# Two layers with attention: two PSUM rings, row-tiled scores, and GpSimd clearing the causal probabilities

### What does this kernel compute?

```python
# stage 1 (plain): scores from x and a weight for each head
att = softmax(einsum('bhte,bhse->bhts', einsum('bhtd,hde->bhte', x_h, w_att_val), x_h) / sqrt(8))
x = x + (einsum('bhts,bhsd->bhtd', att, vx) heads joined) @ out_w.T + out_b
# stage 2 (causal): latent keys and values, rotary embedding
scores = where(tril, einsum('bhqd,bhkd->bhqk', rope(q), rope(k)) / sqrt(8), -inf)
x = x + (einsum('bhqk,bhkd->bhqd', softmax(scores), v) heads joined) @ Wo.T
x = x + moe(rmsnorm(x))            # 4 experts, the best one for each token
# stage 3 (plain): q and k normalised, softmax(q k / sqrt(8)) v, projection, residual
# then 8 experts with a capacity of 1280 tokens each
```

### What does the change do?

The two heads of a pair, which shared the 96 rows of one contraction, go to rows 0 to 47 and 64 to 111 (with two rows for the maximum behind each), and each score matmul works on one head. The key stack loses its zero-padded second copy. PSUM becomes two rings of two slots with two banks each: one for the first pass and the tail (turned values, projection), one for the second pass, the values, the turned maxima and the turned heads. One reduce takes all maxima of a pair of heads; the tail (turning, division) runs once for a sequence and no longer for each half. The split of the maxima moves from VectorE to GpSimd. In the causal stage the second pass has no mask products: GpSimd sets the probabilities above the diagonal to zero after the exponential, and the values wait for that. In the setup the key stack is filled with ones, and four selects on it go.

```diff
-ROWS = 6 * 2 * HD
+ROWS = 6 * HD
+HALF = P // 2
...
-        ps_s = [ps(f"s{t}", [P, 512]) for t in range(2)]
-        ps_st = [ps(f"st{t}", [P, 2, 512]) for t in range(2)]
-        ps_u = ps("u", [P, 512])
-        ps_m = ps("m", [P, 512])
+        max_ring = [ps(f"max{i}", [P, 2, 512]) for i in range(2)]
+        exp_ring = [ps(f"exp{i}", [P, 2, 512]) for i in range(2)]
...
+        def max_place(k, p):
+            return (0, 1, 1, 0)[p] if k % 2 == 0 else (1, 0, 1, 1)[p]
...
-            def scores1(j, k, p, tiles=range(TT)):
+            def scores1(j, k, p):
...
+                place = max_ring[max_place(k, p)]
+                for t in range(TT):
+                    for x in range(2):
+                        rows = slice(HALF * x, HALF * x + ROWS)
+                        q = qst[rows, k, p, t * P:(t + 1) * P]
+                        if causal:
+                            out = place[:, x, 0:P] if t == 0 else place[:, x, P:P + T]
+                            nc.tensor.matmul(out, q, kst[rows, k, p, 0:(t + 1) * P], start=t == 0, stop=False)
+                        else:
+                            i = nc.tensor.matmul(place[:, x, t * T:(t + 1) * T], q, kst[rows, k, p, :],
+                                                 start=True, stop=True)
+                if causal:
+                    for x in range(2):
+                        out = place[:, x, :].rearrange("p (t c) -> p t c", t=2)[:, :, 0:P]
+                        i = nc.tensor.matmul(out, m.ident16[:, :], m.mask_qk[:, :, :], start=False, stop=True)
+                i.then_inc(s_ready, 1)
...
+            def scores2(j, k, p):
...
+                elif p == 1:
+                    pe.wait_ge(exp_done, n)
...
+                else:
+                    pe.wait_ge(exp_done, n)
+                place = exp_ring[(0, 0, 1, 1)[p]]
                 for kt in range(TT):
-                    q0 = P if causal and kt else 0
-                    c0 = T * kt
-                    key = kst[0:ROWS + 4, k, x, p, kt * P:(kt + 1) * P]
-                    out = ps_st[p % 2][:, x, c0:c0 + T - q0]
-                    i = nc.tensor.matmul(out, key, qst[0:ROWS + 4, k, p, q0:T], start=True, stop=not causal)
-                    if causal:
-                        i = nc.tensor.matmul(out[:, 0:P], m.ident16[:, :], m.mask_kq[:, :], start=False, stop=True)
+                    for x in range(2):
+                        q0 = P if causal and kt else 0
+                        rows = slice(HALF * x, HALF * x + ROWS + 2)
+                        key = kst[rows, k, p, kt * P:(kt + 1) * P]
+                        out = place[:, x, T * kt:T * kt + T - q0]
+                        i = nc.tensor.matmul(out, key, qst[rows, k, p, q0:T], start=True, stop=True)
+                i.then_inc(st_ready, 1)
...
-                pe.wait_ge(exp_done, u * UP + 2 * qd + 2)
+                pe.wait_ge(masked if causal else exp_done, u * UP + 2 * qd + 2)
...
+                next_scores(0)
+                if here:
+                    scores2(j, k, 0)
+                if behind:
+                    values(jj, kk, 1)
+                if has_unit(j, k, 1):
+                    turn_max(j + (k + 1) // RING, (k + 1) % RING)
+                if has_output(j, k):
+                    turn_heads(j, k)
+                next_scores(1)
+                if here:
+                    scores2(j, k, 1)
+                if has_normalize(j, k):
+                    turn_values(j, k)
+                next_scores(2)
+                if here:
+                    scores2(j, k, 2)
+                    values(j, k, 0)
+                if has_output(j, k):
+                    output(j, k)
+                next_scores(3)
+                if here:
+                    scores2(j, k, 3)
...
+                scores = max_ring[max_place(k, p)][:, :, 0:(3 * P if causal else 2 * T)]\
+                    .rearrange("p x (t c) -> p x t c", c=P if causal else T)
+                nc.vector.tensor_reduce(neg[:, k % 2, :, :, p].rearrange("p t x -> p x t"), scores,
+                                        AX.X, ALU.max, negate=True).then_inc(s_read, 1)
...
+        @block.gpsimd
...
+            def clear_later(j, k, p):
+                pool.wait_ge(exp_done, (j * RING + k) * UP + p + 1)
+                diagonal = prob[:, p, :, :].rearrange("p x (t c) -> p (x t) c", c=T)[:, :, 0:P]
+                nc.gpsimd.tensor_tensor(gate[:, p:p + 1], m.prior[:, 0:1], m.prior[:, 0:1], ALU.add)
+                nc.gpsimd.affine_select(out=diagonal, in_=diagonal, compare_op=ALU.is_ge, fill=0.0, base=0,
+                                        pattern=[[0, 2 * TT], [1, P]], channel_multiplier=-1).then_inc(masked, 1)
...
-                for x_ in range(2):
-                    for r in range(2):
-                        part = m.kst[:, :, x_, :, :].rearrange("p k q t -> p k (q t)")
-                        n += 1
-                        p.affine_select(out=part, in_=part, compare_op=ALU.not_equal, fill=1.0,
-                                        base=-(ROWS + 2 * x_ + r), pattern=[[0, 4], [0, UP * T]],
-                                        channel_multiplier=1).then_inc(made, 1)
```

More of the change, by code:

```diff
@@ L629, in attend @@
         vst = sb("vst", [P, RING, TT, H // 2, VW])
-        neg = sb("neg", [P, 2, TT, 2, UP])
+        neg = sb("neg", [P, 2, 3 if causal else TT, 2, UP])
+        nil = sb("nil", [P, TT * 2 * UP])
         msp = sb("msp", [P, 2, TT, 2, 2, UP], bf16)
         mrow = sb("mrow", [2 * 2 * UP, 2, T], bf16)
-        prob = sb("prob", [P, UP, 2, SW])
-        usb = sb("usb", [P, 2, T])
-        rec = sb("rec", [P, TT * H // 2])
+        prob = sb("prob", [P, UP, 2, TT * T])
+        gate = sb("gate", [P, UP])
+        usb = sb("usb", [P, QUAD, T])
+        rec = sb("rec", [P, TT, H])
         o = sb("o", [P, TT, D])
@@ L654, in attend @@
         proj_ready, added = sem("proj_ready"), sem("added")
[L655 to L656 removed]
+        masked = sem("masked")
+        STACK_DMAS, MROW_DMAS = 5, 2
         clears = m.serial == 1
@@ L685, in has_unit, with has_normalize, has_output @@
             return not isinstance(j, int) or 0 <= j * RING + k + ahead < UNITS
+        def has_normalize(j, k):
+            return k % 2 == 0 and past(j * RING + k)
+        def has_output(j, k):
+            return k % 2 == 1 and past(j * RING + k - 2)
+        def max_place(k, p):
+            return (0, 1, 1, 0)[p] if k % 2 == 0 else (1, 0, 1, 1)[p]
         @block.sync
@@ L693, in load @@
                 b, p0 = j * 2 + k // 2, UP * (k % 2)
-                rows = m.qk_dram[bass.ds(b, 1), 0:6, :, :, p0:p0 + UP, :].rearrange("o r d x p t -> (o r d x) p t")
-                sp.dma_start(qst[0:ROWS, k, :, :], rows).then_inc(stack_in[k], 16)
                 for x in range(2):
-                    rows = m.qk_dram[bass.ds(b, 1), 6:12, :, x, p0:p0 + UP, :].rearrange("o r d p t -> (o r d) p t")
-                    sp.dma_start(kst[x:ROWS:2, k, x, :, :], rows).then_inc(stack_in[k], 16)
+                    for st, r0 in ((qst, 0), (kst, 6)):
+                        rows = m.qk_dram[bass.ds(b, 1), r0:r0 + 6, :, x, p0:p0 + UP, :]\
+                            .rearrange("o r d p t -> (o r d) p t")
+                        sp.dma_start(st[HALF * x:HALF * x + ROWS, k, :, :], rows).then_inc(stack_in[k], 16)
                 h0 = (H // 2) * (k % 2)
@@ L735, in _ @@
                 sp.wait_ge(emptied, 16 * (UNITS // RING))
-        def pass1_columns(t):
-            return P if causal and t == 0 else T
         @block.tensor
         def _(pe):
-            def scores1(j, k, p, tiles=range(TT)):
+            def scores1(j, k, p):
                 u = j * RING + k
-                if p == 0 and 0 in tiles:
+                if p == 0:
                     pe.wait_ge(stack_in[k], (j + 1) * (STACK_DMAS * 16))
[L747 to L754, removed]
-                    if causal:
-                        i = nc.tensor.matmul(out[:, :, c - P:c], m.ident16[:, :], m.mask_qk[:, :, :],
-                                             start=False, stop=True)
-                    i.then_inc(s_ready, 1)
+                place = max_ring[max_place(k, p)]
[14 more added lines that the diff above has]
+                i.then_inc(s_ready, 1)
@@ new lines, in place_for_scores1 @@
+            def place_for_scores1(j, k, p):
+                s, u = j * RING + k, (j * RING + k) + 2
+                if k % 2 == 0:
+                    if p == 0 and has_output(*((j, k - 1) if k else (j - 1, RING - 1))):
+                        pe.wait_ge(added, j * 2 + k // 2 - 1)
+                    elif p == 0:
+                        if past(u * UP - 2):
+                            pe.wait_ge(s_read, u * UP - 2)
+                    elif p == 1:
+                        if past(u * UP):
+                            pe.wait_ge(s_read, u * UP)
+                    elif p == 2:
+                        pe.wait_ge(s_read, u * UP + 2)
+                    elif has_normalize(j, k):
```

(142 more changed lines are left out.)

137 lines of the change are left out of this document (56 added, 81 removed).

### What does the profiler show before the change?

How to read it: one execution, slowest core, us unless ns; L and a number is a source line. 1 busy time by engine, 2 the same in 40 slices (tenths; PEclk the granted TensorE clock), 3 DMA queues, 4 the chain that set the end, 5 groups by cost and what they waited for, 6 DMA issues and landing times. The chain is left out here.

```text
span 2627.5 us, 58228 instructions
## 1 busy us (share of the span) xinstructions
PE 2133.5 (81%) x17196; PEld 1388.9 (53%) x17196; DVE 1716.2 (65%) x4341; ACT 1353.8 (52%) x2447; POOL 526.5 (20%) x592
## 2 busy tenths in 40 slices
PE   3759999997569799999994179466699999973697
PEld 2425555554457477777764168333255555553586
DVE  6558888886956477777754123499688888855132
ACT  2537777775323255555551034277477777751243
POOL 7510000000433100000003725233000000017354
PEclk9569999998955599999995589778699999975799
DMA  5842223221434322222211267466422222222342
GB/s 166 261 142 96 89 89 96 92 86 60 131 107 139 105 66 64 63 63 65 65 45 49 101 201 237 119 186 199 119 67 65 70 67 67 70 85 96 107 127 57
DMA packets 347350, 274.46 MB, mean 104 GB/s; under 512 B 83635, under 2 KB 296527, under 8 KB 347264
## 3 DMA queue, kind: packets, MB, share of 16 engines
q1 hardware_dynamic: 335936, 248.39, 31.7%
q0 software_dynamic: 11328, 25.04, 2.7%
HBM read 142.03 MB, written 132.47 MB: 104 GB/s over the span
## 5 line engine op out<-in xcount | busy, mean ns | idle before, releaser
L883 DVE TENSOR_REDUCE plain_neg<-plain_s 128x2 f32<-128x512 f32 x1024 | 672.9, 682 | 151.8 <-PE plain_s L754 137.0
L972 ACT ACTIVATE plain_prob<-plain_st 128x1024 f32<-128x1024 f32 x512 | 524.2, 1024 | 236.5 <-PE plain_st L787 231.7
L754 PE MATMUL plain_s<-kept_kst,kept_qst 96*128 96x512 bf16 x1024 | 402.9, 394 | 44.8 <-DMA plain_vst<-v_rows 38.5
L787 PE MATMUL plain_st<-kept_qst,kept_kst 100*128 100x256 bf16 x2048 | 393.2, 274 | 4.4 <-DMA kept_qst<-plain_mrow 4.0
L883 DVE TENSOR_REDUCE causal_neg<-causal_s 128x2 f32<-128x256 f32 (+1 forms) x512 | 284.1, 556 | 145.7 <-PE causal_s L756 139.3
L972 ACT ACTIVATE causal_prob<-causal_st 128x768 f32<-128x768 f32 x256 | 207.7, 811 | 196.9 <-PE causal_st L789 196.9
L806 PE MATMUL plain_u<-plain_prob,plain_vst 128*9 128x256 f32 x4096 | 270.8, 382 | 2.5 <-ACT plain_prob L972 2.3
L787 PEld LDWEIGHTS plain_st<-kept_qst,kept_kst 100*128 100x128 bf16 x2048 | 192.9, 99 | 147.4 <-issue 27.2
L754 PEld LDWEIGHTS plain_s<-kept_kst,kept_qst 96*128 96x128 bf16 x1024 | 99.1, 97 | 199.1 <-DVE plain_neg L883 116.3
L787 PE MATMUL causal_st<-kept_qst,kept_kst 100*128 100x256 bf16 (+1 forms) x1024 | 199.7, 247 | 2.0 <-DMA kept_qst<-causal_mrow 1.9
L754 PE MATMUL causal_s<-kept_kst,kept_qst 96*128 96x256 bf16 (+1 forms) x512 | 172.2, 336 | 15.3 <-DMA causal_vst<-v_rows 12.8
(11 more groups left out here) (306 smaller groups left out, 4030.4 us busy)
## 6 DMA issues: line engine op xcount, KB each, us to landing
kept_qst<-qk_stacks SPq DMA_DIRECT2D x192, 192.0 KB, 2.4
kept_kst<-qk_stacks SPq DMA_DIRECT2D x384, 96.0 KB, 2.5
e_wx<-w_experts SPq DMA_DIRECT2D x35, 514.5 KB, 3.9
slots<-plain_empty SPq DMA_DIRECT2D x16, 645.0 KB, 3.1
e_tok<-slots SPq DMA_DIRECT2D x40, 258.0 KB, 2.8
plain_vst<-v_rows SPq DMA_DIRECT2D x128, 72.0 KB, 2.4
e_tok<-places SPq DMA_DIRECT2D x35, 258.0 KB, 2.9
qk_stacks<-plain_parts SPq DMA_DIRECT2D x64, 128.0 KB, 2.0
```

The source lines that it names most:

```text
L754: i = nc.tensor.matmul(out, q, kst[0:ROWS, k, :, p, 0:c], start=True, stop=not causal)
L787: i = nc.tensor.matmul(out, key, qst[0:ROWS + 4, k, p, q0:T], start=True, stop=not causal)
L883: nc.vector.tensor_reduce(neg[:, k % 2, t, :, p], ps_s[t][:, :].rearrange("p (x c) -> p x c", x=2)[:, :, 0:c], AX.X, ALU.max, negate=True) ...
L972: nc.scalar.activation(prob[:, p, :, :], ps_st[p % 2][:, :, 0:SW], ACT.Exp, scale=SCALE)\
```

### How fast was the old version?

| | before |
|---|---|
| median of 3 runs | 2628.07 us |
| profiled execution: time, span | 2629.19 us, 2627.5 us |
| TensorE matmul busy | 2133.5 us (81%) |
| VectorE busy | 1716.2 us (65%) |
| ScalarE busy | 1353.8 us (52%) |
| GpSimd busy | 526.5 us (20%) |
| exponentials of the plain stages (first and last start) | 512, 175.8 to 2323.8 us |
| exponentials of the causal stage | 256, 906.3 to 1374.3 us |

### Did it help?

New time over old: 1.0169, so slower.

The changed kernel takes 2675.4 us (median of 3, 2670.11 to 2675.61) against 2628.07 us: ratio 1.0169, 95% interval 1.0155 to 1.0183 (the quotient of the two medians, 1.0180, lies inside it). The profiled execution took 2670.11 us, its span is 2668.4 us.

| from first to last exponential, us | first plain | causal | second plain |
|---|---|---|---|
| before | 445.4 | 468.0 | 445.0 |
| after | 444.2 | 518.6 | 444.2 |

What follows compares the result with a forecast made beforehand. TensorE was taken to hold plain and causal stretches, with ScalarE the plain units' bound after the change. Savings of 115 us plain, 45 causal and 8 setup sum to 168 us: 2460 us, 8 in 10 between 2380 and 2560.

Steps and rivals of the forecast that it cites:

- What bounds the plain units once TensorE has less to do: Plain units: TensorE falls below the others, ScalarE at 5.1 us becomes the bound; 6.0 us a unit, 115 us less.
- The waits of the new rings: Plain units: waits between exps, values, copies and in TensorE's order add 0.9 us a unit to ScalarE's 5.1 us.
- The clearing: Causal units: each clearing costs about 0.63 us between exp and values; 6.7 us a unit expected, 45 us less.
- The way to slower that was named, a lower clock: Tighter rings idle TensorE, its granted clock falls, units take 7.5 us or more: 2700 us; slower had 0.06.
- the setup: Setup: the four selects of 3620 ns go; VectorE was ready earlier, so about 8 us less.
- the merged reduce: VectorE: two reduces of 682 ns merge into one, estimated at 1.2 us.
- the row halves: Score matmuls of both passes: if two heads run side by side, half their time, some 1.7 us a plain unit.

### Why was the prediction wrong?

The forecast was 168 us faster, 2460 us; the kernel became 47 us slower, 2675.4 against 2628.07. The main cause is the causal stage, 468.0 us before and 518.6 after: GpSimd's clearing of the probabilities stands between the exponentials and the values, twice in every unit, in a chain that TensorE's order of work makes serial. Without the clearing (and so without the mask) the stage took 432.6 us and the kernel 2578.76. With the clearing kept, and only the fourth score matmuls of the second pass moved ahead of the projection and of the last first-pass scores, the stage took 454.7 us and the kernel 2606.37. Taking out either link alone makes the kernel faster than it was before the change. The larger miss is in the plain stages, where 115 us less were forecast and 2 came.

- **What bounds the plain units once TensorE has less to do: this step failed.** The prediction read TensorE's 89.49 busy us of 90 as the only bound, and so counted on ScalarE's 5.1 us plus 0.9 us of waits, 6.0 us a unit. It overlooked a circle: values of the last unit, the stack loads that wait for them, the DMA of the maxima behind those loads in one queue, the score matmul that needs the maxima, the next values. In the changed kernel this circle holds the plain units at 6.95 us; TensorE waits there for the DMA of the maxima in every unit. With the stack loads waiting only for the last score matmul on their slot, the changed kernel's plain stages went from 444.2 us each to 422.7 and 423.1, which is 43 of the 113 us that were missing. For the kernel before, the reading was right to 1%: with the same edit of the loads its plain stages went from 445.4 and 445.0 us to 441.0 and 440.4, and the kernel from 2630.79 us, measured beside it, to 2621.56. So TensorE's work, 6.9 us a unit, and the loads stood side by side, and taking work from TensorE alone gave 2 us of the expected 115. The Trainium skill ("Trainium Kernel Development and Optimization", Best Practices) advises against judging the distance to the roofline (the hardware's limit) by matmul busy time. The trace bears on that only by the 1% that the loads gave back at 89.49 busy us of 90.
- **The waits of the new rings: mis-sized.** Even with the queue's circle taken out, a plain unit takes 6.6 us, so the waits above ScalarE's 5.1 us are 1.5 us and not 0.9. Moving the fourth score matmuls forward as well didn't change that (421.2 and 422.2 us), but it also made TensorE wait for GpSimd's split of the maxima, 24.1 us in 40 units instead of 3.5. Which of the mutual waits of ScalarE, TensorE, VectorE and GpSimd ends last there stays open.
- **The clearing: size right, place wrong.** One clearing was put at 0.63 us and takes 634 ns. But a one-element instruction of 193 ns runs ahead of it, and with the handing over 0.91 us pass from exponential to values, twice a unit; leaving it out gave 1.34 us a unit, a part of it by the clock (below). The prediction set these against what TensorE saved, 6.7 us a unit; measured were 8.1. It missed what lay behind the values in TensorE's order: projection and first-pass scores with their mask, 1.2 us in the unit that was followed, before the scores for which ScalarE stood idle 1.10 us.
- **Putting the mask products back doesn't help.** With them on TensorE in place of the clearing the kernel took 2676.75 us: a pair's second-pass scores and masks then take 0.81 us (0.56 us in the kernel before), and TensorE is busy for 90.00 of 90 us.
- **The way to slower that was named, a lower clock, is a part.** The granted clock of the causal stretch from 910 to 1340 us was 0.94 on the mean, with stretches of 20 us at 0.79 and 0.78. A pair of units at full clock takes 15.5 us (1061.11 to 1076.64), which makes 497 us for 64 units; by this estimate some 20 of the 50.6 us belong to the clock, and the other 30 to the chain. With the fourth scores first the clock was 1.00 throughout, and without the clearing 0.98, so the gains of these two runs hold the clock's share as well. In the plain stretches (260 to 520 and 1950 to 2340 us) it stayed at 1.00.
- **Right:** the setup, 8.7 us for the 8 that were forecast (the first exponential starts at 167.1 us instead of 175.8); the merged reduce, 1221 ns for the 1.2 us; the row halves, which run side by side: a pair's four first-pass matmuls leave TensorE free after 0.23 us (303.60 to 303.83), where one of two matmuls of before took 0.22 us (299.66 to 299.88). In the causal first pass, where mask products on whole rows follow, the halving was used up: a pair's scores and masks took 0.60 us (1060.51 to 1061.11), and 0.56 us before (the rows stand in the last section).

### What carries over to other kernels?

An engine that is busy in nearly every slice can have a second bound right behind it, a circle that the groups of the profile don't show. Before giving the engine less work, follow one unit in order of time through every queue, and see whether its period closes over a DMA queue and the wait at its head. When an engine works in a fixed order and waits are moved to it, what is put behind a wait matters more than what the work costs: put the product that another engine stands still for first, and the projection after it. Work moved to an idle engine is free only if nobody waits for it.

### What was not expected of the hardware?

Changing between row halves and the whole array costs TensorE time, of which the kernel before, with its scores on 96 and 100 rows, gave no sign. In the changed causal stage the weight load of the mask products behind the tiled first-pass scores idles 0.16 us, and the one of the tiled scores behind the mask 0.21 us; both are put down to issue. In the order of time around 1061 us:

```profile
1060.51 0.34 PE L759 MATMUL causal_max<-kept_kst,kept_qst 48*128 48x128 bf16 x4 [0.34 <-DVE causal_o L949]
1060.78 0.11 PEld L766 LDWEIGHTS causal_max<-kept_mask_qk,kept_ident 128*128 128x128 bf16 x2 [0.16 <-issue]
1060.78 0.39 PE L766 MATMUL causal_max<-kept_mask_qk,kept_ident 128*128 128x256 bf16 x2
...
1061.10 0.12 PEld L826 LDWEIGHTS causal_exp<-kept_qst,kept_kst 50*128 50x128 bf16 x4 [0.21 <-issue]
1061.11 0.34 PE L826 MATMUL causal_exp<-kept_qst,kept_kst 50*128 50x256 bf16 x4
...
1061.29 0.34 PE L759 MATMUL causal_max<-kept_kst,kept_qst 48*128 48x128 bf16 x4
```

Matmuls still run while a weight load idles, so the cost is read from one matmul group's start to the next. The tiled scores take 0.27 us when the mask follows (1060.51 to 1060.78) and 0.18 us when other tiled scores of as many columns follow (1061.11 to 1061.29); the two mask products take 0.33 us (1060.78 to 1061.11), where one such product took 0.11 us in the kernel before (1060.56 to 1060.67), so that two make 0.22. By this estimate the two changes cost 0.2 us a pair, 0.8 us a unit. The Trainium skill ("TensorEngine Tiling (Array Packing)", Key Properties) says that changing the tiling mode drains TensorE; these rows agree, with 0.09 and 0.11 us.

The granted clock fell in the causal stage though TensorE's records stay above 15 of 20 us in every stretch from 900 to 1400 us; two stretches near each other, the clock behind the busy times (a value between 0.50 and 1.00 is a mean of the two levels):

```profile
1100.00:1120.00 20.00, 17.43 (x190) 8.00 (x180) 9.93 (x16) 9.27 (x16) 7.39 (x21) 0.79 0.16 48
...
1140.00:1160.00 20.00, 16.47 (x220) 8.44 (x224) 12.22 (x21) 10.81 (x20) 9.03 (x27) 1.00 0.21 67
```

And seven DMA issues of one unit take SyncE's queue from 303.43 to 307.51 us, 4.1 of the 6.98 us of a plain unit, though the DMA engines are busy for only 0.30 of that stretch (350 to 440 us).
